# Moving the last rows' maximum and addition to ScalarE and GpSimd, and taking the edge rows and the fourth stage's left values back to VectorE, in a two-layer graph network

**Profiler page.** The page is one execution under the profiler, slowest core; times in us unless marked ns, Lnnn a source line. Parts: engine busy times, 40 slices in busy tenths (PEclk is TensorE's granted clock), DMA queues, the critical chain, the costliest instruction groups (busy, mean ns, idle before and its releaser), DMA issues.

```text
span 262.2 us, 4905 instructions; the slowest of 8 cores (261.5 to 262.2 us)
## 1 busy us (share of the span) xinstructions
PE 245.7 (94%) x1422; PEld 232.4 (89%) x1422; DVE 170.8 (65%) x515; ACT 112.8 (43%) x210; POOL 113.0 (43%) x127
## 2 busy tenths in 40 slices
PE   5999999999999999999999999899999999899860
PEld 5898899889999889999898999899989999799750
DVE  1644774344757233759537888937987767879885
ACT  2343325742276422274723117725656654323200
POOL 2179007753069800076540725996309853420000
PEclk9999999999999999999999999999999999999995
DMA  5998007923000300000020000000000000000311
GB/s 127 253 310 292 2 4 207 288 67 119 4 2 0 90 2 0 1 4 0 0 85 9 0 0 2 1 0 2 0 1 5 0 0 2 1 2 19 132 41 49
DMA packets 4729, 13.94 MB, mean 53 GB/s; under 512 B 608, under 2 KB 2656, under 8 KB 4448
## 3 DMA queue, kind: packets, MB, share of 16 engines
q1 hardware_dynamic: 4272, 13.05, 16.2%
q10 hardware_dynamic: 432, 0.59, 0.9%
HBM read 12.06 MB, written 1.57 MB: 52 GB/s over the span
## 4 chain that ended last, share of the span: by engine, by line
PE 70%; DVE 12%; issue 9%; DMA 4%; POOL 2%; ACT 2%; DVEq 1%; SPq 0%; ACTq 0%; POOLq 0%
PE ring L721 12%; PE ring L723 11%; PE ring L722 11%; PE score L722 6%; PE score L723 6%; PE score L721 6%; PE ring L778 3%; PE ring L777 3%; PE ring L781 3%; PE ring L937 3%; DMA td<-in_w 2%; POOL hl_lo L397 2%; DVE stats L1136 2%; DMA xres<-in_x 1%; DVE adjt L1255 1%
## 5 line engine op out<-in xcount | busy, mean ns | idle before, releaser
L409 POOL TENSOR_TENSOR td<-td,adjt 128x512 f32<-128x512 f32 x13 | 16.6, 1291 | 60.5 <-ACT td L539 60.5
L403 POOL TENSOR_TENSOR d_lo<-td,d_hi 128x512 fp32r<-128x512 f32 (+1 forms) x22 | 30.3, 1392 | 13.9 <-ACT d_hi L568 13.9
L721 PE MATMUL ring<-w_hi,ht_hi 128*128 128x384 f32 x93 | 31.6, 339 | 1.5 <-ACT ring L525 1.5
L723 PE MATMUL ring<-w_hi,ht_lo 128*128 128x384 f32 x93 | 31.3, 337 | 0.0
L1331 DVE TENSOR_TENSOR mix<-ring,mix 128x512 fp32r<-128x512 f32 x24 | 15.8, 688 | 23.6 <-ACT mix L499 23.6
L722 PE MATMUL ring<-w_lo,ht_hi 128*128 128x384 f32 x93 | 31.1, 335 | 0.0
L721 PE MATMUL score<-mix,ht_hi 128*128 128x384 f32 (+1 forms) x96 | 29.8, 311 | 0.0
L723 PE MATMUL score<-mix,ht_lo 128*128 128x384 f32 (+1 forms) x96 | 29.6, 308 | 0.0
L722 PE MATMUL score<-mix,ht_hi 128*128 128x384 f32 (+1 forms) x96 | 29.5, 308 | 0.0
L721 PE MATMUL ring<-hl_hi,d_hi 128*128 128x386 f32 x84 | 28.7, 342 | 0.8 <-POOL hl_lo L397 0.8
L723 PE MATMUL ring<-hl_hi,d_lo 128*128 128x386 f32 x84 | 28.6, 340 | 0.0
(11 more groups left out here) (184 smaller groups left out, 629.6 us busy)
## 6 DMA issues: line engine op xcount, KB each, us to landing
w_stage<-in_w SPq DMA_DIRECT2D x7, 576.0 KB, 4.7
adjt<-in_adjt SPq DMA_DIRECT2D x2, 1024.0 KB, 9.9
adjn<-in_adj SPq DMA_DIRECT2D x2, 640.0 KB, 12.2
vec<-in_vec SPq DMA_DIRECT2D x1, 960.0 KB, 11.9
xres<-in_x SPq DMA_DIRECT2D x2, 384.0 KB, 9.5
out<-xres SPq DMA_DIRECT2D x1, 768.0 KB, 4.1
out<-xres SPq DMA_DIRECT2D x4, 192.0 KB, 1.9
adjt<-in_w SPq DMA_DIRECT2D x1, 576.0 KB, 10.7
```

Source lines behind the costliest of these rows:

```text
L403: pool.tensor_tensor(d_lo[:, J, 0:w], td[:, J, 0:w], d_hi[:, J, 0:w].bitcast(F32), ALU.subtract).then_inc(weight_lo, 1)
L409: pool.tensor_tensor(td[:, J, 0:S], td[:, J, 0:S], adjt[s % 2][:, J, :], ALU.mult).then_inc(weight_done, 1)
L721: pe.matmul(dst, a[0], b[0], start=start, stop=False, skip_group_check=onto_seed)
L723: return pe.matmul(dst, a[1], b[0], start=False, stop=stop, skip_group_check=onto_seed)
```

**Starting point.**

| what | value |
|---|---|
| time, median of 3 runs | 263.72 us (263.43 to 263.77) |
| the profiled execution | 263.9 us |
| span of its slowest core | 262.2 us (8 cores: 261.5 to 262.2) |
| TensorE busy (PE) | 245.7 us, 94% |
| VectorE busy (DVE) | 170.8 us, 65% |
| ScalarE busy (ACT) | 112.8 us, 43% |
| GpSimd busy (POOL) | 113.0 us, 43% |
| mean granted TensorE clock, each core | 0.986 to 0.992 |

**Task.**

```python
h = relu(layernorm(x))
for l in range(2):                                # L0
    u_left  = h @ (h @ W_left[l].T).T / sqrt(384)
    u_right = h @ (h @ W_right[l].T).T / sqrt(384)
    u = u_left * upper_and_diagonal(adj) + u_right * transpose(strict_upper(adj))
    e = exp(u) * adj
    ctx = (e / (e.sum(2) + 1e-10)) @ (h @ W_lin[l].T + b_lin[l])
    h = relu((ctx - mean) / (std + 1e-3) * ln_a[l] + ln_b[l])
x = x + h
h = relu(layernorm(x))
p = softmax(h @ h.T / sqrt(384)) * adj            # L1
a = p / (p.sum(2) + 1e-10)
ctx = above(a) @ (h @ Wl.T + bl) + diagonal(a) * (h @ Ws.T + bs) + below(a) @ (h @ Wr.T + br)
out = x + relu((ctx - mean) / sqrt(var + 1e-12) * gamma + beta)
```

**Patch.**

- Last rows. For all rows of graph 0 and for blocks 0 to 2 of graph 1, VectorE stops after the scale and shift (`affine`); ScalarE takes the maximum with zero (`relu_rows`), and GpSimd adds the result to `xres`. Block 3 of graph 1 stays on VectorE.
- The low values of the next block come at step 2, 3, 3 of `soft_block`, and no longer at 3, 5, 5.
- Edge rows of stages 2 and 3. Blocks 2 and 3 of stage 2 and block 3 of stage 3 were normalised by ScalarE and scaled and shifted by GpSimd; now VectorE does all blocks.
- Left values of stage 3. Their bias is seeded by ScalarE; ScalarE rounds them out of PSUM, VectorE computes the low half from PSUM; the sum in `pt` and GpSimd's low half go.
- The seeds of `hr` and `hs`, block 0, stage 5, follow the rounding of weights 1 and 2, and no longer 2 and 3.

```diff
 V_LIN, V_LN_A, V_LN_B, V_LEFT, V_RIGHT, V_SELF, V_GAMMA, V_BETA = 0, 2, 3, 4, 5, 6, 7, 8
-LOW_STEPS = (3, 5, 5)
+LOW_STEPS = (2, 3, 3)
...
 JOB_AT = {n: job for job, n in JOBS.items()}
-SEEDS = ([("hr", 4, k) for k in range(NB)] + [("hs", 4, k) for k in range(NB)] +
+SEEDS = ([("hl", 3, k) for k in range(NB)] + [("hr", 4, k) for k in range(NB)] + [("hs", 4, k) for k in range(NB)] +
...
         context_scaled = sem("context_scaled")
-        normed_act = sem("normed_act")
-        scaled = sem("scaled")
-        shifted = sem("shifted")
         pre_scaled = sem("pre_scaled")
...
         out_done = sem("out_done")
+        normed = sem("normed")
+        relu_done = sem("relu_done")
+        last_ready = sem("last_ready")
         dve_chain = sem("dve_chain")
...
         def value_low(s, name, k):
-            if s < 4:
+            if s < 3:
                 return value_lo, value_number(s, name, k) + 1
             if (s, name) == (4, "hr"):
-                return value_lo, 16 + k + 1
-            return value_lo_dve, [(4, "hl"), (5, "hl"), (5, "hr")].index((s, name)) * NB + k + 1
+                return value_lo, 12 + k + 1
+            return value_lo_dve, [(3, "hl"), (4, "hl"), (5, "hl"), (5, "hr")].index((s, name)) * NB + k + 1
...
             for b in range(NB):
-                sp.wait_ge(out_ready[1], b + 1)
+                if b == NB - 1:
+                    sp.wait_ge(last_ready, 1)
+                else:
+                    sp.wait_ge(out_ready[1], b + 1)
                 sp.dma_start(out[1, b * P:(b + 1) * P, :], xres[1][:, b, :]).then_inc(out_done, 16)
...
                     pool.tensor_tensor(own, own, below[:, :], ALU.mult).then_inc(adj_masked, 1)
-
-            def scale_and_shift(q, b):
-
-                block = rows_of[q][:, b, :]
-                pool.wait_ge(normed_act, shared_number(q, b))
-                pool.tensor_tensor(block, block, vec[:, V_LN_A, :], ALU.mult).then_inc(scaled, 1)
-                pool.wait_ge(scaled, shared_number(q, b))
-                pool.tensor_tensor(block, block, vec[:, V_LN_B, :], ALU.add).then_inc(shifted, 1)
             pool.wait_ge(xhat_ready_dve, NB - 1)
...
                     split_w(w_number(s + 1, 0))
-                    for b in SHARED[2]:
-                        scale_and_shift(2, b)
                 weights_of(s, 0)
                 weights_of(s, 1)
                 weights_lo(s, 0)
                 weights_lo(s, 1)
-                if s > 0:
+                if 0 < s < 3:
                     values_lo(s, "hl", hl_hi[x], hl_lo[x])
...
             mask_adj(0)
-            for b in SHARED[3]:
-                scale_and_shift(3, b)
-
             pool.wait_ge(xhat_ready_dve, (NB - 1) * prenorms(5))
...
                 weights_lo(5, J)
+            for x, bs in ((0, range(NB)), (1, range(NB - 1))):
+                for b in bs:
+                    pool.wait_ge(relu_done, count(x, b))
+                    pool.tensor_tensor(xres[x][:, b, :], rows_of[4 + x][:, b, :], xres[x][:, b, :],
+                                       ALU.add).then_inc(out_ready[x], 1)
+
         @block.scalar
...
                     n = value_number(s, name, k)
-                    if s < 4:
+                    if s < 3:
                         act.wait_ge(value_biased, n + 1)
...
                     act.wait_ge(soft_read, count(q - 4, c))
+                elif what == "mr":
+                    act.wait_ge(mixed_lo, mixed_number(q, what, c) + 1)
                 elif (what, q) == ("hr", 4):
                     act.wait_ge(value_hi, value_number(q, what, c) + 1)
                 elif what == "hr":
                     act.wait_ge(*value_low(q, what, c))
                 else:
                     act.wait_ge(self_copied, count(q - 4, c))
-                bias = V_RIGHT if name == "hr" else V_SELF
+                bias = {"hl": V_LIN + 1, "hr": V_RIGHT, "hs": V_SELF}[name]
                 act.activation(bank(name, s, k)[:, 0:H], vec[:, bias, :], ACT.Copy).then_inc(seeded, 1)
...
                                       scale=ctx_rs[:, b:b + 1], bias=ctx_nb[:, b:b + 1])
-
-            def shared_norms(q):
-
-                act.wait_ge(context_scaled, q + 1)
-                for b in SHARED[q]:
-                    context_norm(q, b).then_inc(normed_act, 1)
             def self_values(s, bs=range(NB)):
...
                     context_rows(2)
+                    seed("hl", 3, 0)
                     mixed_hi_of(s, "mr")
-                    shared_norms(2)
+                    for k in range(1, NB):
+                        seed("hl", 3, k)
+                    values_hi(3, "hl", hl_hi[1], [0])
                     exp_of(s, 0)
+                    values_hi(3, "hl", hl_hi[1], range(1, NB))
                     pre_norm(4, xhat)
                     exp_of(s, 1)
                     for k in range(NC):
                         feature_hi(s + 1, k)
                     weight_hi_of(s, 0)
                     weight_hi_of(s, 1)
-                    values_hi(s, "hl", hl_hi[x])
                     continue
...
             upper_scores(4, 1)
-            shared_norms(3)
             for k in range(NB):
...
                 weight_hi_of(5, J)
-                if J > 1:
-                    seed(("hr", "hs")[J - 2], 5, 0)
+                if J in (1, 2):
+                    seed(("hr", "hs")[J - 1], 5, 0)
+            def relu_rows(s, b):
+
+                act.wait_ge(normed, count(s - 4, b))
+                act.activation(rows_of[s][:, b, :], rows_of[s][:, b, :], ACT.Relu).then_inc(relu_done, 1)
+
             for b in range(NB):
...
                     seed("hs", 5, b + 1)
+                if b < 2:
+                    relu_rows(4, 2 * b)
+                    relu_rows(4, 2 * b + 1)
+                else:
+                    relu_rows(5, b - 2)
+            relu_rows(5, NB - 2)
...
                     pe.wait_ge(mixed_lo, mixed_number(q, what, c) + 1)
-                elif what in ("hl", "hr") and q < 4:
+                elif what in ("hl", "hr") and q < 3:
...
                 for b in bs:
-                    if name in ("hr", "hs"):
+                    if (name, s, b) in SEEDS:
                         pe.wait_ge(seeded, SEEDS.index((name, s, b)) + 1)
                     else:
                         wait_bank(name, s, b)
                             add_bias(s, name, slot, b)
                     for k in range(NC):
                         m = mm3(bank(name, s, b)[:, 0:H], feat(s, k, b * P, (b + 1) * P), weight(slot, k),
-                                k == 0 and s < 4, k == NC - 1, name in ("hr", "hs"))
+                                k == 0 and s < 3, k == NC - 1, (name, s, b) in SEEDS)
                     m.then_inc(ring_full, 1)
...
                 dve.wait_ge(dve_chain, block_moments(NB - 1, last))
-            def edge_scale():
+            def edge_scale(own_rows=False):
                 yield from steps(dve.tensor_scalar(uvar, var, RSQRT_SCALE * H / (H - 1.0), 1e-30, ALU.mult, ALU.max))
                 yield from rsqrt(den)
                 yield from steps(dve.scalar_tensor_tensor(nt, uvar, 1 / RSQRT_SCALE, den, ALU.mult, ALU.mult))
                 yield from steps(dve.tensor_scalar(nt, nt, 1e-3, None, ALU.add))
                 yield from steps(dve.reciprocal(ctx_rs, nt))
-                dve.scalar_tensor_tensor(ctx_nb, mean, -1.0, ctx_rs, ALU.mult, ALU.mult).then_inc(context_scaled, 1)
+                if not own_rows:
+                    dve.scalar_tensor_tensor(ctx_nb, mean, -1.0, ctx_rs, ALU.mult, ALU.mult).then_inc(context_scaled, 1)
             def centre(q, b):
...
                 normed, added = {}, {}
-                own = [b for b in range(NB) if b not in SHARED[q]]
                 last = None
                 for b in range(NB + 2):
-                    if b in own:
+                    if b < NB:
                         normed[b] = mark(affine(q, b))
-                    if b - 1 in own:
+                    if 0 < b <= NB:
                         dve.wait_ge(dve_chain, normed[b - 1])
-                    elif b - 1 in SHARED[q]:
-                        dve.wait_ge(shifted, shared_number(q, b - 1))
-                    if 0 < b <= NB:
                         added[b - 1] = mark(add_rows(q, b - 1))
...
                 dve.wait_ge(dve_chain, centred)
+                if b < NB - 1:
+                    affine(5, b).then_inc(normed, 1)
+                    return
                 yield from steps(affine(5, b))
-                add_rows(5, b).then_inc(out_ready[1], 1)
+                add_rows(5, b).then_inc(last_ready, 1)
             def first_graph_rows():
-                normed = []
                 for b in range(NB):
-                    normed.append(mark(affine(4, b)))
-                    yield
-                for b in range(NB):
-                    dve.wait_ge(dve_chain, normed[b])
-                    add_rows(4, b).then_inc(out_ready[0], 1)
+                    affine(4, b).then_inc(normed, 1)
```

(18 more changed lines are left out.)

**Forecast.** TensorE was taken to bound the kernel until its last product, then VectorE sets the end. 1.2 us before the last graph plus 1.6 us in the tail gave 2.8 us, 263.7 to 260.9 us, range 259.2 to 262.9.

**Effect.** The edit hardly moved the run time (-0.29%).

The changed kernel takes 263.1 us (262.52 to 263.58, 13 runs) against 263.77 us (263.43 to 264.03, 13 runs) on the same chip: ratio 0.9971, interval 0.9963 to 0.998. It is faster by 0.7 us where 2.8 us were forecast, and lies above the forecast range of 259.2 to 262.9 us. The profiled execution took 262.74 us, before 263.9; the span of its slowest core 261.2 us, before 262.2. The granted clock of the eight cores is 0.985 to 0.990, before 0.986 to 0.992. In seven of the 13 runs the slowest core shows 0.981 to 0.983 and the kernel takes 263.1 to 263.6 us; in the other six, the profiled one among them, a core at 0.985 to 0.988 is the slowest and it takes 262.5 to 262.8 us.

A forecast was written before the change was run, and what follows sets the result against it.

The forecast's parts named there:

- the number of held operations: Tail: GpSimd's seven additions stretch two VectorE operations that read two SBUF tiles; some 1 us together with ScalarE's delay.
- ScalarE's delay: Tail: ScalarE's maxima stand in front of the next value rounding; inside the some 1 us charged with two stretched operations.
- Its 2.5 less 1: Tail: about 2.5 us saving, less some 1 us for stretched operations and ScalarE's delay, given as 1.6 us.
- The strongest way to the other side: Tail: all seven additions stretch VectorE by 0.8 us, 5.6 us against 3.8 + 1.2; about 264.4 us; chance of slower 0.08.
- What leaves VectorE: Tail: seven additions at about 0.55 us leave VectorE, 3.8 us, before the cap.
- The cap: Tail: last product, 1.3 us ahead of VectorE, plus the 1.2 us low-value wait limit the saving to about 2.5 us.
- TensorE's 1.2 us wait for the low values: Tail: this TensorE wait goes with the low values' earlier place, and counts toward the 2.5 us cap.
- Before the tail: Up to the last graph: left values 0.7 us and stage-three rows 0.5 us make TensorE 1.2 us earlier.
- the left values: Fourth stage: VectorE lowers them straight from PSUM and GpSimd's four operations go, 0.7 us.
- VectorE's edge rows: Stage-three rows: no queueing behind GpSimd, two operations shrink, one more centring and normalisation; about 0.5 us net.
- The seeds: Last graph's self seed follows the third weight rounding: TensorE's 1.5 us wait goes, but little of it reaches the end.

**Why the prediction was wrong.**

**The main cause.** The seven additions that left VectorE came back to it as time in which it was held. While GpSimd adds two SBUF tiles, a VectorE operation of two SBUF inputs that begins meanwhile does not end before the addition does. In the changed kernel six operations of the tail lose 3.5 us that way. With GpSimd's additions cut to one column, and everything else as it was, the kernel took 260.11 us instead of 263.1: the additions' length costs 3.0 us, 2.7 us of it in the trace as a shorter tail. With maximum and addition put back on VectorE it took 262.78 us, and with this move alone on the kernel before it took 264.18 us against 263.9. So the move of the last rows' work is a loss of about 0.3 us, and the 0.7 us by which the changed kernel is faster come from the rest of it, which alone is worth 1.1 us. Part of the loss may be TensorE's clock and not the tail's length: in seven of the changed kernel's 13 runs the slowest core shows a granted clock of 0.981 to 0.983, and these runs take 263.1 to 263.6 us where the other six take 262.5 to 262.8. The prediction had no term for it.

The Trainium skill, "SBUF — State Buffer", section "Who interferes with whom", says that a VectorE instruction with two SBUF inputs contends with a GpSimd instruction that reads SBUF, and that the order of issue, not the shape of the operation, decides who blocks. By that rule the holds depend on the sources and not on the size; the trace agrees, with a 128x1 operation of 0.16 us that took 0.94 us and ended 0.02 us after GpSimd's addition, while a `TENSOR_SCALAR` whose scalars are columns (0.26 us) and a subtraction with one source in PSUM (0.55 us) ran at their own length during other additions.

**The step that failed: the number of held operations.** The prediction named this mechanism and its size for one operation, 0.8 us, and took two holds, "some 1 us" together with ScalarE's delay. There were six, of 0.3 to 0.8 us each, 3.5 us together. (Two holds of 0.8 us are 1.6 us by themselves, so even the prediction's own count was charged too low; charged in full, its sum is about 2.1 us and not 2.8. Its 2.5 less 1 is also 1.5 and not the 1.6 that it added.) The operation that it had read was a wide one, 1.37 us instead of 0.55. Five of the six held ones work on one column: three steps of the square root's chain and two small steps beside it, 0.14 to 0.16 us each. In a chain in which each step waits for the one before, an addition of 1.0 to 1.3 us started beside it mostly finds one to hold (six of the seven additions held one operation each), and the steps behind it wait too. ScalarE's part can be seen as 0.5 us, the time for which VectorE waits for a rounding behind ScalarE's maxima once the additions are cut to one column; in the changed kernel a hold covers it. Without the maxima the kernel took 262.91 us, but then fewer operations were held (2.5 us) and TensorE's clock fell to half on six cores, so that time does not measure it. The strongest way to the other side in the prediction, all seven additions holding VectorE for 0.8 us each, was near to what happened in the tail: 3.5 us came back and not 5.6, against gains that were smaller too, 2.4 us in the tail and 1.4 us ahead of it where that way had 3.8 and 1.2.

**What leaves VectorE: near in size by luck, wrong in reason.** Seven additions of about 0.55 us were counted as 3.8 us, capped at 2.5 by the last product. Without the holds, the tail from the first row to the last addition shrank from 25.18 to 22.82 us, by 2.4 us. The cap was not the product: in that run it had ended 0.9 us before VectorE read it, right behind its own previous block. The saving was smaller because the four additions of the first graph stood in gaps of the chain. In the kernel before, the step from the chain's third to its fourth operation took 0.65 us with an addition between, and without one it takes 0.37 us; the four cost 1.0 us in all. The other three, each behind a scale and shift that it waits for, cost 0.66 us each. That makes 3.0 us, of which 0.5 us go to the wait for ScalarE's rounding. The cap also counted on TensorE's 1.2 us wait for the low values going with their earlier place; it was 2.8 us in the changed kernel, and still 0.9 us with one-column additions, because VectorE sets it.

**Before the tail: right in size, the split only roughly.** The forecast was 1.2 us at the last graph; it was 1.4 us (VectorE's first read of the last graph's context comes 219.64 us behind TensorE's first product of values instead of 221.02). The prediction gave 0.7 us to the left values and 0.5 us to VectorE's edge rows. With the edge rows shared again and the tail as before, that read comes at 220.03 us, so the left values bring 1.0 us and the edge rows 0.4. The kernel took 262.6 us that way beside 262.78 us without the sharing, which shows no gain by the edge rows; but a pause of 0.46 us of VectorE that the other kernels have in their tail was absent, so this comparison does not settle what the edge rows are worth at the end. The left values' four low halves had kept GpSimd busy for 5.0 us; with them gone GpSimd is through with the adjacency masks 2.0 us earlier (166.4 us behind the first product instead of 168.4), and VectorE's chain of stage 4 begins 0.8 us earlier and without the operations that these had stretched (its first integer step takes 0.17 us instead of 0.42), also with the rows still shared. What VectorE saves in stage 4 by doing all rows itself is 0.3 us on its chain (14.77 against 15.05 us from its first step to the transposes), but in stage 3 the same work puts the transposes off by 0.3 us (144.66 against 144.32 us behind the first product). That second price was left out of the sum.

**The seeds: right.** The prediction said that of TensorE's longest wait behind the start, 1.5 us, little would reach the end. With the seeds and the tail both put back the wait returned and the time was 262.71 us beside 262.78 with the tail alone put back: TensorE's wait for the low values shrank from 2.6 to 1.2 us in exchange.

**What to carry to other kernels.**

Work moved from VectorE to GpSimd is not off VectorE if both read SBUF: count, in the timeline, how many two-input VectorE operations would begin while GpSimd's operation runs, the one-column ones of a dependent chain too, and charge each with the rest of GpSimd's operation. An operation that stands in a latency gap of such a chain costs about half its length, so taking it out saves that half. And a wait of TensorE is worth only what the engine that sets the end gains by it: ask that engine's row, not TensorE's sum of waits.

**What the runs showed that I had not expected.**

- A VectorE operation on 128x1 is held as a wide one is: 0.94 us instead of 0.16 us. Two in a row can be held by two additions in a row (0.60 and 0.86 us).
- A `TENSOR_SCALAR` with constants, one tile in and one out, was held too: in stage 4 of the kernel before, one on 128x4 took 0.42 us instead of 0.17 and ended at 181.66 us, GpSimd's mask at 181.63. Two of the same kind on one column were not: they took 0.15 and 0.14 us at 250.14 and 250.20 us of the changed kernel, beside an addition that ended at 251.08. The Trainium skill, "SBUF — State Buffer", section "Who interferes with whom", lists `tensor_scalar` among the operations that can take the shared pair by their own mode, under conditions; the trace agrees for the one on 128x4.
- GpSimd is held as well: its addition of 0.99 to 1.02 us took 1.32 us where it was issued at 249.76 us, just after VectorE had begun a two-input operation at 249.61 us.
- VectorE stands still once for 0.46 to 0.48 us behind an aggregation or a scaling, at other places in kernels that differ only elsewhere: in the kernel before in the last graph's row 1, with one-column additions in row 2. No GpSimd operation ran there. It shifts a stage by 0.4 us between otherwise equal kernels (from row 1 to row 2 it took 6.1 us with the tail put back, and 5.7 us with the edge rows shared as well, where the pause is missing); its cause was not looked for.
- A wait of TensorE can cost more than its length. In the kernel without the maxima, TensorE waited 2.2 us in the tail on every core; on six of them its granted clock was then about half for some 3 us (0.51 from 245.3 to 248.7 us on core 0), the products took 0.53 us instead of 0.34, and the last addition came 0.75 us later than on the two cores whose clock stayed full.
